# A four-layer vision tower on one core: where the layer weights are fetched, the order of the last attention slot, and when the next layer's first maxima are turned

**Profile.** How to read it: one execution, slowest core, us unless ns; L and a number is a source line. 1 busy time by engine, 2 the same in 40 slices (tenths; PEclk the granted TensorE clock), 3 DMA queues, 4 the chain that set the end, 5 groups by cost and what they waited for, 6 DMA issues and landing times. The chain is left out here.

```text
span 3364.3 us, 87624 instructions
## 1 busy us (share of the span) xinstructions
PE 2931.8 (87%) x27838; PEld 2149.2 (64%) x27838; DVE 2333.5 (69%) x6242; ACT 1926.4 (57%) x3586; POOL 1597.4 (47%) x1854
## 2 busy tenths in 40 slices
PE   8789999899999988999999899999989576772785
PEld 8656666577666666766666686666658465661453
DVE  7657777577777766867776587777768688877110
ACT  6447777565677765667776566777767333330221
POOL 0345555135555532645554154555523466661677
PEclk9879999888999998999999899999999788785897
DMA  8433333202333330223333103333310011111233
GB/s 335 144 79 84 85 84 85 52 1 53 82 84 84 85 84 9 38 69 88 88 83 85 31 16 73 86 84 87 85 47 1 5 34 35 37 49 5 54 60 40
DMA packets 210673, 228.15 MB, mean 68 GB/s; under 512 B 53920, under 2 KB 196094, under 8 KB 210430
## 3 DMA queue, kind: packets, MB, share of 16 engines
q1 hardware_dynamic: 198840, 216.40, 26.3%
q0 software_dynamic: 11264, 8.66, 1.9%
q10 hardware_dynamic: 326, 0.15, 0.0%
HBM read 50.18 MB, written 17.51 MB: 20 GB/s over the span
## 5 line engine op out<-in xcount | busy, mean ns | idle before, releaser
L1032 DVE TENSOR_REDUCE negmax<-ps 99x4 f32<-99x792 f32 x1024 | 1005.1, 982 | 280.9 <-PE ps L740 271.7
L582 ACT ACTIVATE probs<-ps 99x792 f32<-99x792 f32 x1024 | 847.5, 828 | 353.1 <-PE ps L727 325.1
L727 PE MATMUL ps<-Q,K 49*99 49x198 f32 x4096 | 449.9, 299 | 84.1 <-ACT probs L582 62.1
L784 PE MATMUL ps<-probs,V 99*32 99x198 f32 (+1 forms) x8192 | 470.2, 348 | 0.0
L727 PEld LDWEIGHTS ps<-Q,K 49*99 49x99 f32 x4096 | 264.3, 166 | 249.7 <-ACT probs L582 108.2
L740 PE MATMUL ps<-K,Q 48*99 48x198 f32 x4096 | 378.4, 264 | 13.0 <-DVE negmax L1032 9.9
L481 POOL CAST hi<-xqk 128x396 fp32r<-128x396 f32 x256 | 133.3, 521 | 539.9 <-ACT xqk L561 532.9
L740 PEld LDWEIGHTS ps<-K,Q 48*99 48x99 f32 x4096 | 272.6, 167 | 28.4 <-DVE negmax L1032 21.1
L784 PEld LDWEIGHTS ps<-probs,V 99*32 99x32 f32 (+1 forms) x8192 | 220.3, 112 | 100.8 <-issue 4.8
L483 POOL TENSOR_TENSOR lo<-xqk,hi 128x396 fp32r<-128x396 f32 x256 | 268.0, 1047 | 20.5
L906 PEld LDWEIGHTS ps<-wfc,hid 128*99 128x99 f32 x2048 | 239.3, 168 | 33.2 <-issue 18.1
(11 more groups left out here) (245 smaller groups left out, 5776.5 us busy)
## 6 DMA issues: line engine op xcount, KB each, us to landing
Q<-hi SPq DMA_DIRECT2D x512, 99.0 KB, 3.4
K<-hi SPq DMA_DIRECT2D x512, 99.0 KB, 3.5
xt<-in_x SPq DMA_DIRECT2D x16, 2352.0 KB, 9.6
Q<-lo SPq DMA_DIRECT2D x256, 99.0 KB, 3.5
K<-lo SPq DMA_DIRECT2D x256, 99.0 KB, 3.5
out_dram<-h SPq DMA_DIRECT2D x64, 98.0 KB
table<-r_g SPq DMA_DIRECT2D x64, 98.0 KB
Q<-mT SPq DMA_DIRECT2D x256, 6.2 KB
```

The lines of the kernel that those rows point to most:

```text
L582: act.activation(probs[:, 2 * g:2 * g + 2, :], ps[0:R, 0:2, 0:2 * W], ACT.Exp, scale=SCALE).then_inc(probs_ready, 1)
L727: last = pe.matmul(ps[0:R, o, t * W:(t + 1) * W], K[rows, b, c, im * W + t * R:im * W + (t + 1) * R], Q[rows, b, c, im * W:(im + 1) * W], ...
L784: last = pe.matmul(ps[32 * i:32 * i + 32, 4, c * W:(c + 1) * W], V[0:rows_k, b, im * 2 + tk, hd, :], probs[0:rows_k, im * HEADS + hd, tk * ...
L1032: dve.tensor_reduce(negmax[:, im, :, :, c].rearrange("p t o -> p o t"), ps[0:R, 2:4, 0:2 * W].rearrange("p o (t c) -> p o t c", t=2), AX.X ...
```

**Starting point.**

| what | value |
|---|---|
| device time, median of 3 runs | 3388.35 us (3383.95 to 3391.8) |
| the profiled execution's own time | 3365.99 us |
| its span | 3364.3 us |
| TensorE (PE) busy | 2931.8 us, 87% |
| VectorE (DVE) busy | 2333.5 us, 69% |
| ScalarE (ACT) busy | 1926.4 us, 57% |
| GpSimd (POOL) busy | 1597.4 us, 47% |
| mean granted TensorE clock, share of full | 0.912 |

**Reference program.**

```python
for i in range(DEPTH):                     # DEPTH = 4, BATCH = 64, DIM = 128, HID = 256
    y = layernorm(h, ln1_w[i], ln1_b[i])   # h: 64 images x 197 tokens x 128
    qkv = (y @ qkv_w[i] + qkv_b[i]).reshape(B, NTOK, 3, HEADS, hd)
    ...
    attn = jax.nn.softmax(jnp.einsum('bhnd,bhmd->bhnm', q, k) * scale, axis=-1)
    o = jnp.einsum('bhnm,bhmd->bhnd', attn, v)
    o = o.transpose(0, 2, 1, 3).reshape(B, NTOK, DIM)
    h = h + (o @ proj_w[i] + proj_b[i])
    y = layernorm(h, ln2_w[i], ln2_b[i])
    y = jax.nn.gelu(y @ fc1_w[i] + fc1_b[i], approximate=False)
    h = h + (y @ fc2_w[i] + fc2_b[i])
```

**Modification.** Three things move, and no arithmetic changes. The layer weights leave slot 26: at the end of a layer SP issues those of the next layer's attention and, once this layer's are folded, of the next layer's MLP; fc2's bias lands in a buffer of its own (`bfc2_raw`) and VectorE copies it. The tail of the last slot is in another order: ScalarE's halves of the normalisation of MLP pairs 0 and 1 leave the last slot, and the first GELU and the first up projection stand before the output's second turn (ScalarE) and before the first output projection (TensorE). The next layer's first scores start one MLP round earlier, and both images' maxima are turned inside MLP rounds 29 and 31, where before one was turned in round 30 and the other in the next layer's first slot.

```diff
-            SCORES = {26: (0,), 27: (1, 2), 28: (3, 4), 29: (5, 6), 30: (7,)}
+            SCORES = {25: (0,), 26: (1,), 27: (2, 3), 28: (4, 5), 29: (6,), 30: (7,)}
...
             def z_bank(p):
-                return 5 if p < 4 else 7
+                return 5 if p < 4 or p >= 28 else 7
...
-                def mlp_weights(l, n0):
-
+                def mlp_weights(l):
                     wait(sp, weights2_ready, l)
-                    wait(sp, hbias2, n0)
-                    sp.sem_inc(passed, 1)
...
-                    sp.dma_start(bfc2[:, :], A["fc2_b"][l].partition_broadcast(R)).then_inc(raw2_in, 16)
+                    sp.dma_start(bfc2_raw[:, :], A["fc2_b"][l].partition_broadcast(R)).then_inc(raw2_in, 16)
...
-                        if type(k) is int and k == PAIRS - 6:
-                            mlp_weights(l, n0)
-                            if more:
-                                attention_weights(l + 1)
...
                     if more:
+                        attention_weights(l + 1)
+                        mlp_weights(l + 1)
                         first_slots(n0 + PAIRS)
 
                 attention_weights(0)
+                mlp_weights(0)
                 first_slots(0)
...
                         exps(n, 0, on)
-                        maxima(n, 1)
                         if "tail" in on:
+                            maxima(n, 1)
...
                         output(n, 0)
-                        if "kload" not in on and "maxima" not in on:
-                            normed2(0)
                         exps(n, 5, on)
...
-                        if "kload" not in on and "maxima" not in on:
-                            normed2(1)
                         exps(n, 7, on)
...
                         n = n0 + PAIRS - 1
-                        normed2(2)
+                        normed2(0)
                         oU_free(n, 1, {})
                         output(n, 1)
                         oT_free(n, 0)
                         out_T(n, 0)
                         transposed(0)
+                        normed2(1)
+                        act.wait_ge(weights2_ready, l + 1)
+                        gelu(0)
                         oT_free(n, 1)
                         out_T(n, 1)
                         transposed(1)
-                        act.wait_ge(weights2_ready, l + 1)
-                        gelu(0)
+                        normed2(2)
                         normed2(3)
...
+                        if more and p == 29:
+                            maxima(n1, 0)
                     if more:
-                        maxima(n1, 0)
+                        maxima(n1, 1)
...
                         if not first:
                             values(n - 1, b3, 3, False)
-                        max_T(n, 1, mT_ready, n * 2 + 1)
+                            max_T(n, 1, mT_ready, n * 2 + 1)
...
+                        if p == 28 and more:
+                            pe.wait_ge(v_ready, n0 + (PAIRS + 3))
...
                         turn(n, 1, False)
-                        proj(n, 0)
                         pe.wait_ge(weights2_ready, l + 1)
                         up(0)
+                        proj(n, 0)
...
-                            if p == 30:
-                                max_T(n1, 0, mT_ready, n1 * 2)
+                            if p == 31:
+                                max_T(n1, 1, mT_ready, n1 * 2 + 1)
                         down(p)
...
+                            if p == 29:
+                                max_T(n1, 0, mT_ready, n1 * 2)
...
+                        if p == 0:
+                            dve.wait_ge(weights2_ready, l + 1)
...
                         dve.tensor_copy(wfc2[:, :, :], wfc2_raw[:, :, :])
+                        dve.tensor_copy(bfc2[:, :], bfc2_raw[:, :])
```

More of the change, by code:

```diff
@@ L254, in build @@
             bfc2 = sb("bfc2", [R, D])
+            bfc2_raw = sb("bfc2_raw", [R, D])
             eps_t = sb("eps_t", [R, 4])
@@ L698, in _ @@
                 maxima(0, 0)
+                maxima(0, 1)
                 with act.Fori(0, DEPTH - 1) as l:
@@ L973, in _ @@
                         max_T(0, 0, mT_ready, 0)
+                max_T(0, 1, mT_ready, 1)
                 with pe.Fori(0, DEPTH - 1) as l:
```

**Predicted.** TensorE was taken to set the pace where the change acts. Gains of 32.4 us (loads), 8 us (handover) and 3 us (maxima) were summed to 43 us: 3388 - 43 = 3345 us, between 3325 and 3367.

**Effect.** The kernel now needs 1.5% less time.

The changed kernel takes 3335.51 us (median of 4 runs, 3325.19 to 3343.28); the kernel before took 3387.07 us (3383.95 to 3391.8) beside it. The ratio is 0.9845, with a 95% interval of 0.981 to 0.9879: about 52 us less, and between 41 and 64 us. The profiled executions differ by 3364.3 - 3323.5 = 40.8 us of span, at nearly the same mean granted clock (0.912 and 0.913). Both were quicker than the median of their kernel, the one before by more: it took 3365.99 us, 21 us less than that median, and the one after 3325.19 us, 10 us less. That is why the two traces show some 11 us less of a difference than the medians.

What follows compares the result with a forecast made beforehand.

Steps and rivals of the forecast that it cites:

- The loads are worth 32.4 us: At slot 27 in three layers, nearly all of 32.4 us lost to TensorE's stop and the low clock after comes back.
- The handover gains 2 us in each layer, 8 us in all: From attention's last exponential to the MLP's third GELU: table load and GELU wait overlap the last output projection, 8 us.
- The maxima gain 1 us in each of three layers, 3 us: Turning the next layer's maxima inside the MLP saves 1 us for each of three layers, 3 us.
- Nothing is given back: Across the kernel: the 43 us sum holds only gains, with no term for time lost elsewhere.
- The other side: Last slot and MLP's last rounds: rearranged waits lower the clock longer, time near 3428 us; chance of slower 0.04.

Runs made afterwards that it cites:

- the later pair: Traces of the changed kernel with the weight loads put back into slot 26, and of the unaltered changed kernel beside it: 3364.56 us and 3343.4 us.

**Why the prediction was right in its main step and what it missed.**

The prediction was 3345 us, 43 us less; measured were 3335.5 us, about 52 us less, within its range.

The main cause of the measured gain is the place of the weight loads in SP's queue. Seventeen loads, issued in one piece ahead of a row of maxima, made the scores wait 6.0 to 6.5 us for that row in each of three layers, and TensorE's granted clock fell to half with the wait. With that move alone the kernel took 3338.99 us against 3382.4, and the three slots around the stop came down by 37.1 us in sum over the layers; with the same loads left in the attention but three to a slot it took 3328.78 us; with the loads put back into the changed kernel, 3364.56 us against its 3343.4. The wait came from the block in the queue, not from the transfers themselves.

The second cause is the new order of the last slot: alone it took 3358.47 us against 3382.4, some 26 us less (18 to 34). The parts do not add up. Order and maxima together, with the loads put back, were worth 13 us (5 to 20), and the loads 21 us on top of them.

- *The loads are worth 32.4 us.* The mechanism was right and the size a little low: 37.1 us between the two traces, 29.8 us between the later pair. It was counted from missing matmuls in four windows of 20 us behind the stops, which left out a shortfall ahead of them (204 and 225 matmuls instead of 234 in the windows before the first and the third). In the trace of before, the first layer lost 17.0 us to the stop; in three other kernels that have the stop it lost 9.6 to 9.8 us, so that trace's first layer was a dear one.
- *The handover gains 2 us in each layer, 8 us in all, as the GELU's table load and the wait behind the first GELU overlap the output projection.* The sum came near, 11.4 us in the changed kernel (77.6 to 66.3 us) and 6.6 us with the new order alone, but the mechanism failed for the most part. The overlap gave 2.3 us: TensorE's idle time in the handover fell from 11.6 to 9.3 us, since the wait of 1.85 us for the GELU became one of 1.78 us for ScalarE's copy of the turned output behind it. The other 9.1 us are the same matmuls run at a higher granted clock (0.71 to 0.89 instead of 0.64 to 0.76), which the prediction had not counted. The clock was higher in the first three layers with the order alone too (0.70 to 0.71); why, no run settles.
- *The maxima gain 1 us in each of three layers, 3 us.* This step failed. Alone they measured a ratio of 1.0004 (0.9973 to 1.0036), too wide to tell 3 us, but the traces show no gain where it was put: from the last GELU to the next layer's first exponential 0.3 us less in sum over three layers. The start of the tower grew by 3 us, since the second turn of maxima now comes ahead of the first exponential. The prediction had itself read that the wait at a layer's start was not for the maxima, and gave them 3 us all the same.
- *Nothing is given back.* This was not said but implied by the sum, and it missed: in the third and fourth layers the clock fell one slot earlier than in the trace of before, in slot 30, the last but one, which took 19.5 us instead of 13.8; 11.4 us in each of two executions of the changed kernel.
- *The other side: rearranged waits lower the clock for longer.* That is this last effect, at 11.4 us instead of the 83 us that the other side would have needed.

That the forecast came so near is in part luck. In the two traces 37.1 us at the stop and 11.4 us in the handover stand against 11.4 us in slot 30 and 3.0 us at the start, and 6.8 us in the first slots lie within the spread of single executions; together they make 40.8 us, near the 43 us of the sum, from terms that were each off. The medians say 52 us (41 to 64), as the traced execution of the kernel before was quicker than its median by 21 us and that of the changed kernel by 10 us.

**What to carry to other kernels.**

Transfers that nobody needs soon must not stand in one piece ahead of a transfer that the next matmul needs: the urgent one waits for the issue of the whole block, here 9.8 us. Look for the slack of the urgent transfer and put the others behind it, or in pieces smaller than the slack; here both took the stop away to within 0.1 us. And price a wait of TensorE with the clock behind it: waits of 6.0 to 6.6 us cost 9.4 us at the least and 17.0 us at the worst.

When a new order shortens a stretch, split the gain into idle and busy time of the engine that sets the pace. Here the handover came out 11.4 us shorter, which looks like the overlap that was meant; only 2.3 us of it were idle time.

**What the runs showed of the hardware.**

The issue times of a block of loads add up. With the loads put back into the changed kernel, the seventeen held SP's queue for 9.8 us, and four strided bias loads alone for 3.1 us, 0.8 us each, where most contiguous ones took 0.3 to 0.4 us. The Trainium skill, page "DMA: Bandwidth & Descriptors", section "Issuing engines are not separate DMA queues", calls the issue time usually small beside the DMA. For the transfers of Q and K here that holds (some 0.6 us of issue, some 3.4 us from issue to landing); seventeen issues in a row are still 9.8 us for whoever stands behind them.

The same kernel's executions spread with the granted clock. The kernel before took 3360.17 us at a mean clock of 0.911 and 3392.26 us at 0.901 on one chip, and the kernel with only the loads moved took 3326 to 3327 us twice at 0.917 and 3351 to 3354 us twice at 0.908. Two traces of the changed kernel differ by 18.5 us, of which 14.6 us lie in slots 0 to 2 and 4.3 us in slot 31. Over all traces slots 0 to 2 of a layer took between 41.6 us, at a mean grant of 1.00, and 54.8 us, at 0.72. Where the clock stays full, a stage repeats closely: the three slots around the stop, without the block of loads, took 172.1 to 172.3 us over the four layers in four executions of three kernels. A gain of a few us in such a stage can be read from a trace, where the medians of the maxima alone left 9 us of gain to 12 us of loss open.
